# Stage 2 of a metaformer layer: the scaling of the first chunk of each step goes from VectorE to ScalarE

## The edit

ScalarE scales and shifts the first chunk of each step (`first_scaled`), in two activations with a scale and a bias for each partition. It does so for step 0 before its first eviction, and for each later step one step ahead, between the evictions of chunk 0 and chunk 1. VectorE keeps the scaling of the other two chunks and all roundings; before it rounds a first chunk it waits for the new semaphore `s2_first`.

```diff
+        s2_first = sem("s2_first")
...
-            for b in range(THIRDS):
-                hold_q(0, b)
-            with act.Fori(1, STEPS) as k:
-                for b in range(THIRDS):
-                    hold_q(k, b)
+            def first_scaled(k):
+                for h in range(HALVES):
+                    v = vabs[:, 0, bass.ds(k, 1), h * CHUNK:(h + 1) * CHUNK].rearrange("p k n -> p (k n)")
+                    ins = act.activation(v, v, ACT.Identity, bias=fin[:, 4, h:h + 1], scale=fin[:, 3, h:h + 1])
+                ins.then_inc(s2_first, 1)
+
+            def stage2(k, ahead=True):
+                hold_q(k, 0)
+                if ahead:
+                    first_scaled(k + 1)
+                hold_q(k, 1)
+                hold_q(k, 2)
+
+            act.wait_ge(s1_abs, STEPS)
+            act.wait_ge(s1_ext, 6)
+            first_scaled(0)
+            stage2(0)
+            with act.Fori(1, STEPS - 1) as k:
+                stage2(k)
+            stage2(STEPS - 1, ahead=False)
...
             def rounded(k, b):
-                dve.wait_ge(s2_level, THIRDS * k + b + 1)
+                if b == 0:
+                    dve.wait_ge(s2_first, k + 1)
+                else:
+                    dve.wait_ge(s2_level, (THIRDS - 1) * k + b)
...
-            def levels(k, ahead=True):
+            def levels(k):
                 for b in range(THIRDS):
                     if b + 1 < THIRDS:
                         scaled(k, b + 1)
-                    elif ahead:
-                        scaled(k + 1, 0)
                     rounded(k, b)
 
-            scaled(0, 0)
             levels(0)
             with dve.Fori(1, STEPS - 1) as k:
                 levels(k)
-            levels(STEPS - 1, ahead=False)
+            levels(STEPS - 1)
```

## The computation

```python
a = jnp.abs(x)                                   # x: C=256 channels, 96 x 96 pixels
mn = a.min(axis=(1, 2), keepdims=True)
ptp = a.max(axis=(1, 2), keepdims=True) - mn
q = jnp.floor(255.0 * (a - mn) / ptp)
f = jnp.fft.fftshift(jnp.fft.fft2(q), axes=(-2, -1))
...
out = jnp.abs(jnp.fft.ifft2(jnp.fft.ifftshift(f * m, axes=(-2, -1))))
```

## The kernel as it stood

| | |
|---|---|
| median of 3 runs | 614.97 us (612.36 to 616.12) |
| profiled execution, its own time | 616.28 us |
| its span | 614.6 us |
| busy over the span: TensorE / VectorE / ScalarE | 464.7 / 435.0 / 254.1 us |
| first scaling of stage 2 starts | 104.47 us |
| copy of the finished Fourier sums starts | 134.68 us |
| granted TensorE clock, 104 to 112 us / 112 to 116 / 116 to 131 | 0.50 / 0.97 / 1.00 |

### Its profile

One profiled execution on the slowest core, in us unless ns is written; L12 is line 12 of the kernel. 1 busy time (PEld: TensorE's weight loads), 2 busy tenths in 40 slices (PEclk: granted clock), 3 DMA queues, 4 the chain that ended last, 5 costly groups with the idle time before them and its releaser, 6 DMA issues.

```text
span 614.6 us, 8361 instructions
## 1 busy us (share of the span) xinstructions
PE 464.7 (76%) x2577; PEld 358.5 (58%) x2588; DVE 435.0 (71%) x1103; ACT 254.1 (41%) x401; POOL 192.1 (31%) x156
## 2 busy tenths in 40 slices
PE   0699983879999999995000064999999999999960
PEld 0588872654555454442000062798988988988960
DVE  6599998972043999999778866987667677667310
ACT  1699994654334467663451101433133133133100
POOL 3425455003126544651100006104144154152050
PEclk9999998897999999998555555999999999999995
DMA  8950000011018579987967002001021021021010
GB/s 285 300 204 0 0 0 1 0 51 36 18 34 138 103 183 235 297 217 194 266 274 257 0 2 78 27 0 53 19 70 43 27 70 45 27 69 35 1 61 9
DMA packets 34058, 57.28 MB, mean 93 GB/s; under 512 B 3686, under 2 KB 24428, under 8 KB 33900
## 3 DMA queue, kind: packets, MB, share of 16 engines
q1 hardware_dynamic: 20588, 37.93, 17.8%
q0 software_dynamic: 13440, 18.96, 15.4%
HBM read 33.13 MB, written 23.74 MB: 93 GB/s over the span
## 4 chain that ended last, share of the span: by engine, by line
PE 45%; DVE 27%; issue 10%; DMA 9%; ACT 3%; DVEq 2%; POOL 2%; SPq 0%; ACTq 0%; POOLq 0%
PE ps L1362 17%; PE ps L1376 15%; DMA rows<-in_x 7%; PE ps L1199 6%; DVE stats L896 3%; DVE arena L919 3%; DVE vabs L829 2%; DVE qmax L868 2%; DVE stats L767 2%; PE ps L1330 2%; ACT arena L550 2%; DVE rows L887 1%; POOL out_tokens L506 1%; PE ps L1343 1%; DVE arena L1012 1%
## 5 line engine op out<-in xcount | busy, mean ns | idle before, releaser
L500 POOL DMA_INDIRECT got<-token_table,idx_get x36 | 37.1, 1029 | 182.6 <-DVE res L1145 97.7
L683 ACT ACTIVATE act_out<-ps,b_s 128x512 f32<-128x512 f32 x72 | 49.4, 688 | 90.5 <-PE ps L1362 89.8
L1199 PE MATMUL ps<-wq_s,arena 128*128 128x256 f32 x288 | 82.1, 406 | 0.7 <-ACT arena L625 0.7
L1376 PE MATMUL ps<-w_hi,hid_hi 128*128 128x256 f32 x288 | 81.4, 283 | 0.0
L1376 PE MATMUL ps<-w_lo,hid_hi 128*128 128x256 f32 x288 | 80.8, 281 | 0.0
L1376 PE MATMUL ps<-w_hi,hid_lo 128*128 128x256 f32 x288 | 80.8, 281 | 0.0
L1199 PE MATMUL ps<-wv_s,arena 128*128 128x256 f32 x288 | 71.9, 400 | 0.0
L477 POOL TENSOR_TENSOR arena<-arena 128x512 f32<-128x512 f32 x36 | 47.3, 1405 | 71.0 <-ACT arena L617 71.0
L1199 PEld LDWEIGHTS ps<-wv_s,arena 128*128 128x128 f32 x288 | 55.0, 199 | 8.4 <-issue 0.6
L1362 PE MATMUL ps<-ln_hi,w_hi 128*128 128x512 f32 x144 | 58.0, 403 | 1.2 <-ACT ln_hi L689 0.8
L1362 PE MATMUL ps<-ln_lo,w_hi 128*128 128x512 f32 x144 | 57.8, 402 | 0.0
(11 more groups left out here) (167 smaller groups left out, 893.5 us busy)
## 6 DMA issues: line engine op xcount, KB each, us to landing
token_table<-rows SPq DMA_DIRECT2D x18, 520.0 KB, 3.8
rows<-in_x SPq DMA_DIRECT2D x18, 512.0 KB, 5.1
rows<-in_x POOLq DMA_DIRECT2D x18, 512.0 KB, 8.0
out_tokens<-vabs SPq DMA_DIRECT2D x18, 512.0 KB, 6.1
arena<-in_inv_basis SPq DMA_DIRECT2D x18, 256.0 KB, 3.0
w_raw<-in_w SPq DMA_DIRECT2D x2, 1024.0 KB, 6.2
arena<-in_fwd_basis SPq DMA_DIRECT2D x1, 1242.0 KB, 7.1
got<-token_table,idx_get POOLq DMA_INDIRECT x36, 2.9
```

The source lines that it names most:

```text
L500: pool.indirect_dma_start(got[b][:, j, :], None, table[:, :], bass.IndirectOffsetOnAxis(idx_get[:, b, j:j + 1].bitcast(u32), 0)).then_inc( ...
L683: act.activation(act_out[:, t % 4, :], ps[:, 2 + t % 2, :], ACT.Gelu_apprx_tanh, bias=b1_s[:, t:t + 1]).then_inc(s5_gelu, 1)
L1199: ins = pe.matmul(o, lhs[:, h * CHUNK + j * P:h * CHUNK + (j + 1) * P], w[:, h, :], start=bias is None and h == 0, stop=h == HALVES - 1)
L1376: ins = pe.matmul(o, x[b][:, t, js], w[:, t, :], start=t == 0 and x is hid_hi and w is w2_hi, stop=last)
```

## Expected

VectorE was taken to bound stage 2 at about 4.5 us a step; the new chain's terms also summed to 4.5, with the start's 0.3 us gain given back. Forecast 615.4 us, range 612.6 to 618.6.

## Measured

The kernel now needs 0.68% more time.

The changed kernel takes 618.78 us (median of 6 runs, 617.67 to 619.47) against 614.88 us of the kernel before (6 runs, 612.36 to 616.12): ratio 1.0068, 95% interval 1.0045 to 1.0091, a loss of 2.8 to 5.6 us. It was forecast within 1%, which holds, at 615.4 us with a range to 618.6, which doesn't.

What follows compares the result with a forecast made beforehand.

Steps and rivals of the forecast that it cites:

- the right chain: Stage 2, ScalarE and TensorE: evictions of chunks 0 and 1, two passes, Fourier matmuls and transposes sum to 4.5 us a step.
- VectorE's relief: Stage 2: one chunk's two passes, 1.0 us a step, leave VectorE, whose time becomes waiting, so nothing is won.
- the two passes' price: ScalarE, stage 2: 0.7 us for each pass of 512 columns with scale and bias, 1.4 us a step.
- the TensorE part of the ring: Stage 2: Fourier matmuls let the next transposes start 0.44 us later; those take 0.74 until the next step's eviction.
- The 0.44: TensorE, stage 2: time in us from the Fourier matmuls to the start of the next transposes.
- From the first scaling to the first eviction: Start of stage 2: gains about 0.3 us, as ScalarE's first two passes (1.5) run beside VectorE's.
- the drain behind the last step's first eviction: End of stage 2: with TensorE's thinner feed at half clock, gives back the start's 0.3 us or a little more.
- the other three come to nothing: Stage 2: the start's gain of about 0.3 us is given back by the half-clock feed and the drain.
- everything behind stage 2 is only shifted: After stage 2: the work only moves in time; no size of its own was given.
- priced the clock only within the stage: Stage 2: sparser matmuls keeping the clock at 0.50 would at most double TensorE's part, 5 to 6 us more, 621.

## Looking back

### Why the forecast had the right chain and the wrong time

**The main cause.** The change moves two passes a step from VectorE, which bounded stage 2, into ScalarE's program order between the evictions of chunk 0 and chunk 1. There they lengthen a ring, a chain of waits that closes on itself from one step to the next, through ScalarE and TensorE, to 4.90 us a step, longer than the 4.54 us in which VectorE had delivered a step before. Added alone to the kernel before, with VectorE's work left as it was, idle passes at this place gave the same 4.90 us a step and 617.92 us, against 617.85 of the changed kernel on the same chip. Put elsewhere in ScalarE's order, the same passes gave 4.58 us a step and 615.27 us. So what was lost in stage 2 was lost to where the passes stand, and not to their amount or to the new handoff. This is 1.6 to 1.8 us of a timed loss of 3.6 to 3.9 by the medians; the rest is taken up below, and its cause stays open.

**Right: VectorE's relief is worth nothing.** The forecast took 1.0 us a step off VectorE and said that it would become waiting. It did: VectorE's busy time in the middle 15 us of the stage fell from 15.00 to 11.66, and its roundings now wait up to 1.3 us.

**Right: the two passes' price.** It was estimated at 0.7 us of pitch (from one start to the next) for 512 columns with scale and bias by partition, from 256 columns with such operands (0.49) and 512 without (0.51). From the first pass to the next eviction the trace has 124.99 - 123.58 = 1.41 us, for the two 0.70 each; a single pass, where the two stand apart, takes 0.80 to 0.81. The Trainium skill (ScalarE: Activation LUTs, section "What ACT_TABLE_LOAD costs") gives 186 ns and 0.833 ns a column for an activation with immediates, 93 ns more for each operand by partition, and an overlap of 93 ns back to back; for two operands and 512 columns that makes, as an estimate by that page, 0.80 us, and 0.71 of pitch. The trace agrees, with 0.80 and 0.70.

**Wrong: the TensorE part of the ring.** The forecast summed 0.92 (eviction) + 1.4 (passes) + 1.02 (eviction) + 0.44 (Fourier matmuls until the next transposes start) + 0.74 (transposes until the next eviction) to 4.5 us (the terms make 4.52), equal to VectorE's step, and called it a draw. The 0.44 was read in the drain, the stage's last step, which stands behind TensorE's loop, and the gap between the eviction's end and the Fourier matmuls was put at nothing. Inside the loop the trace has 0.67 for the one and 0.15 for the other:

| part of the ring | forecast | changed kernel | its TensorE loop written out |
|---|---|---|---|
| eviction 0 to first pass | 0.92 | 0.92 | 0.93 |
| two passes | 1.4 | 1.41 | 1.41 |
| eviction 1 to Fourier matmuls | 1.02 | 1.17 | 1.05 |
| these to the next transposes | 0.44 | 0.67 | 0.47 |
| transposes to the next eviction | 0.74 | 0.73 | 0.74 |
| a step | 4.52 | 4.90 | 4.60 |

With TensorE's steps written out, so that its addresses are constants and its queue has no register instructions at those matmuls, a step took 4.60 us and stage 2 was 30.8 us long instead of 31.8 to 32.0. So the forecast's 0.44 nearly holds for that code (0.47), and what the loop adds, 0.3 us a step, was left out: over the four steps of the loop 1.2 us. Whether the register instructions alone make it is not shown, since the loop's own control went with them. Even written out, stage 2 was 0.6 us longer than in the kernel before.

**How stage 2 adds up.** From the first scaling to the first eviction the change saves 0.2 us (3.51 against 3.71), about as forecast. Step 0, in which TensorE still runs at the half clock, loses 0.4 (5.02 from its first eviction to that of step 1, against 4.64), the four steps of the loop lose 1.9 (19.57 against 17.70), and the drain behind the last step's first eviction gives back 0.2 (3.93 against 4.16). The sum is 1.8 us, and as the other three come to nothing, as forecast, the steps of the loop are the whole of it. In the kernel before the first of these four took 4.07 us and the others 4.54 to 4.55: TensorE, now at the full clock, caught up with VectorE (its transposes of chunk 0 started 0.42 us behind the rounding in step 1 and 0.05 in step 2). The changed kernel's ring has no such reserve.

**Left out: the clock behind the stage.** Stage 2 accounts for 1.6 to 1.8 us, and the timed loss is 3.6 to 3.9 us by the medians (intervals 1.7 to 4.2 and 2.8 to 5.6). The forecast said that everything behind stage 2 is only shifted, and priced the clock only within the stage, where nothing happened: it rises to full at about 112 us in both kernels (0.97 and 0.98 from 112 to 116 us). Behind it, while VectorE works out the coefficients and TensorE has less to do (2.58 of the 4 us from 141 to 145 us in the kernel before, still at 1.00), and as the work resumes, the granted clock falls to 0.50 (from 2.4 to 1.2 GHz; 145 to 155 us in that kernel's second trace), and stays there for a different time in each run. In the 20 us around the start of stage 3 its mean was between 0.66 and 0.91 in eight traces, and the same work, from the finished coefficients to the first query maximum, took 13.7 to 18.2 us. The Trainium skill (TensorE: Matmul & The Clock Gate, Part 1) says that the number of matmuls at the lower clock varies from run to run of one kernel, with the phase in which it starts. Two traces of the kernel before fit that, with 0.83 and 0.74 in that stretch; no run here shows the phase.

Over whole programs, 22 runs of the kernel before had a mean granted clock of 0.894, and 11 runs of the changed one 0.891. That is 0.003 of 616 us, which, as an estimate, is 1.8 us of TensorE time. Runs at the same clock bear it out: on one chip the two runs of the kernel before and the three of the changed one at 0.891, the only value that both have there, took 615.98 and 617.67 us on average, 1.7 apart, as much as stage 2 lost. So the rest of the loss goes with the lower clock, as far as so few runs tell. No trace shows where: from the coefficients to the first query maximum both traces of the changed kernel took 15.0 us, and those of the kernel before 15.2 and 16.6 in executions (616.28 and 617.86 us) that were longer than any of the six runs beside the first result.

**What stays open.** Whether the change itself makes the slower clock more likely is not settled. With the passes in another place stage 2 was 0.4 us shorter than in the kernel before, and still the kernel took 1.1 us more by the medians, at a mean clock of 0.893. So a longer stage 2 seems not to be needed for it, though the interval of that loss (0 to 2.3 us) reaches down to nothing. A delay of 1.9 us ahead of stage 2, with nothing else changed, cost 1.4 to 4.6 us, which allows both the delay alone and twice as much.

### What to carry to other kernels

Before work goes to an engine with idle time, draw the ring that passes through its program order: what it does between two instructions that other engines wait for counts in full, even when the engine is idle for a third of the stage. Here 10 of 15 us busy was no room at one place, where the step grew from 4.54 to 4.90 us, and nearly enough at another, with 4.58. Take the ring's terms from the loop that will run it, not from the code ahead of it or behind it, where addresses are constants. And for a change of under 1%, compare runs at the same mean granted clock before blaming the edit for all of the difference.

### What the runs showed of the hardware

A rolled TensorE loop showed on the path: 0.12 us more between an eviction and the matmuls that read it, and 0.20 more from these four matmuls to the next transposes, both gone when the loop was written out. In the rolled loop a register instruction of 64 ns stands in the weight loads' queue for each of these matmuls; in the other there is none.

Long times go with a low mean clock: of ten runs of the kernel before with a delay of 1.9 us ahead of stage 2, the fastest and the slowest were 7.0 us apart (614.63 and 621.65), with mean granted clocks of 0.894 and 0.886.
